# GpSimd drains in the scatter stream of the first expert layer

**Profile.** One profiled execution on the slowest core, in us unless ns is written; L12 is line 12 of the kernel. 1 busy time (PEld: TensorE's weight loads), 2 busy tenths in 40 slices (PEclk: granted clock), 3 DMA queues, 4 the chain that ended last, 5 costly groups with the idle time before them and its releaser, 6 DMA issues. The chain is left out here.

```text
span 9588.8 us, 123266 instructions
## 1 busy us (share of the span) xinstructions
PE 6202.8 (65%) x26564; PEld 4687.7 (49%) x26565; DVE 4703.0 (49%) x10894; ACT 2951.3 (31%) x6917; POOL 5753.9 (60%) x6146
## 2 busy tenths in 40 slices
PE   8767777777777887885888655554444465454621
PEld 4345555565555676663887344443333343332311
DVE  6657777777777756775676311111111132121216
ACT  4344444444444411111222133333333311110100
POOL 2255555555555501777775777777777666666662
PEclk9889898989889898887999777777677787777765
DMA  3366666666666633332766344443333341221115
GB/s 132 111 202 185 182 188 184 184 187 187 184 185 188 180 93 112 91 91 79 200 196 179 107 120 118 120 118 101 100 101 100 96 129 41 43 45 37 44 29 172
DMA packets 668184, 1232.84 MB, mean 129 GB/s; under 512 B 168780, under 2 KB 417024, under 8 KB 667891
## 3 DMA queue, kind: packets, MB, share of 16 engines
q0 software_dynamic: 296176, 717.44, 27.5%
q1 hardware_dynamic: 344261, 473.72, 15.9%
q10 hardware_dynamic: 27580, 39.79, 1.2%
HBM read 1087.91 MB, written 150.62 MB: 129 GB/s over the span
## 5 line engine op out<-in xcount | busy, mean ns | idle before, releaser
L970 POOL DMA_INDIRECT e_kv<-KV,e_idx x1712 | 1622.6, 948 | 1216.2 <-PE e_psA L1087 695.4
L2558 POOL DMA_INDIRECT s_x<-XN,s_idx x1712 | 1622.8, 948 | 589.6 <-issue 500.8
L2616 PE MATMUL s_psA<-s_x,s_oh 128*128 128x257 f32 x1712 | 664.3, 477 | 1113.2 <-DMA s_x<-XN,s_idx 1018.9
L2958 POOL DMA_INDIRECT t_g<-G,t_idx x1024 | 1008.7, 985 | 480.8 <-issue 479.3
L2653 DVE TENSOR_TENSOR NS<-s_psA,NS 128x257 f32 x856 | 364.5, 426 | 1743.6 <-PE s_psA L2617 1743.4
L1646 POOL DMA_INDIRECT SD<-o_pay,o_pos x880 | 936.0, 1064 | 325.7 <-issue 269.3
L1071 PE MATMUL e_psQ<-QA,e_oht 128*128 x3424 | 991.5, 440 | 136.6 <-issue 78.9
L2616 PEld LDWEIGHTS s_psA<-s_x,s_oh 128*128 128x128 f32 x1712 | 403.2, 243 | 1225.6 <-issue 1153.2
L1071 PEld LDWEIGHTS e_psQ<-QA,e_oht 128*128 128x128 f32 x3424 | 713.1, 216 | 274.6 <-issue 157.0
L3091 PE MATMUL t_psH<-t_xT,t_w 128*128 128x512 f32 (+1 forms) x832 | 377.9, 616 | 680.6 <-ACT t_H L3076 567.6
L2617 PE MATMUL s_psA<-s_x,s_oh 128*128 128x257 f32 x1712 | 625.1, 452 | 0.0
(11 more groups left out here) (593 smaller groups left out, 11471.8 us busy)
## 6 DMA issues: line engine op xcount, KB each, us to landing
o_dbf<-DBF SPq DMA_DIRECT2D x128, 512.0 KB
f_w<-in_L_ffn_Wd_dram SPq DMA_DIRECT2D x57, 1024.0 KB
e_relb<-REL SPq DMA_DIRECT2D x107, 512.0 KB, 4.5
o_dlo<-DLO SPq DMA_DIRECT2D x128, 256.0 KB
e_kv<-KV,e_idx POOLq DMA_INDIRECT x1712, 3.7
s_x<-XN,s_idx POOLq DMA_INDIRECT x1712
YD<-t_y ACTq DMA_DIRECT2D x50, 512.0 KB, 2.7
h_yt<-YD SPq DMA_DIRECT2D x10, 2560.0 KB
```

The lines of the kernel that those rows point to most:

```text
L970: pool.indirect_dma_start(kv[:, s, t, :], None, k.KV, bass.IndirectOffsetOnAxis(ap=idx[:, s, t:t + 1], axis=0)).then_inc(kv_in[s][g], 16)
L2558: pool.indirect_dma_start(x[:, s, t, 0:C], None, k.XN2, bass.IndirectOffsetOnAxis(ap=idx[:, s, t:t + 1], axis=0)).then_inc(x_in[s], 16)
L2616: pe.matmul(psA[:, u % 4, 0:C + 1], oh[:, o, 2 * u, :], x[:, s, 2 * u, :], start=True, stop=False)
L2958: pool.indirect_dma_start(g[:, s, j, :], None, k.G, bass.IndirectOffsetOnAxis(ap=idx[:, s, j:j + 1], axis=0)).then_inc(g_in[s], 16)
```

**Starting point.**

- Time, median of 3 runs (lowest to highest): 9579.4 us (9573.47 to 9582.55)
- Time of the profiled execution, and its span: 9590.4 us, 9588.8 us
- Busy: PE, DVE, ACT, POOL: 65%, 49%, 31%, 60%
- Edge scatters (L1646), first and last start: 3785.6 us, 5180.6 us
- Edge scatters: number, busy, mean, median: 880, 936.0 us, 1064 ns, 972 ns
- 4200 to 4400 us (groups): PE, DVE, POOL busy; PE clock: 165.86, 158.38, 150.86 us; 0.85
- 4900 to 5100 us (tiles): PE, DVE, POOL busy; PE clock: 174.37, 141.30, 154.90 us; 0.97

**Task.**

```python
def _L0_ffn_ref(x, W1, b1, Wg, bg, Wd, bd):
    xf = x.reshape(-1, orig_shape[-1])                   # 6250 x 256, layer-normed before
    H = jax.nn.gelu(xf @ W1 + b1, approximate=False)     # hidden 1024
    probs = jax.nn.softmax((H @ Wg + bg) / TEMP, axis=-1)
    assign = jnp.argmax(probs, axis=-1)
    for e in range(Wd.shape[0]):
        y = H @ Wd[e] + bd[e]
        sel = (assign == e)[:, None]
        out = out + jnp.where(sel, probs[:, e:e + 1] * y, 0.0)
```

**Change tried.**

`pool.drain()` is an instruction of GpSimd's own stream; the engine goes on to the next instruction when those before it are complete. One is put ahead of the scatters of blocks 0, 2 and 4 of each group (30 in all). One more is put at the beginning of each of the 57 tiles' turns, ahead of the result scatter of tile j-2.

```diff
@@ -1958,6 +1958,8 @@
                     if n == 2 and more:
                         power(g + 1)
                     if n < BG - 1:
+                        if n % 2 == 0:
+                            pool.drain()
                         sort.pool_step(pool, *group_place(g, n))
             groups(pool, body)
             pool.wait_ge(zeroed, 16)
```

**Outcome.** Run time went up by 2.5%.

The changed kernel took 9819.4 us (median of 8 runs, 9813.0 to 9828.5) against 9581.1 us before (median of 8, 9573.5 to 9585.4). The ratio is 1.025, 95% interval 1.0238 to 1.0261, so it is slower by 238 us. The profiled execution has a span of 9811.9 us.

The account below looks back on a forecast made before the run. GpSimd's issue of indirect DMAs was taken to set the pace in groups and tiles. The sum was 9579 + 122 (tiles) + 54 (groups) = 9755 us, 1.8% slower, with a range of 9690 to 9800 us.

Parts of the forecast that it names:

- GpSimd sets the pace: In tiles and groups, GpSimd's rate of issuing indirect DMAs bounds the time; other engines' added slack gives nothing back.
- the price of 2.55 us per drain: Attention-stage gap between gathers grows from 0.30 to 2.85 us at a drain; 2.55 us each was taken for scatters.
- The sum for the tiles: In the tiles, 48 of 57 drains lie on the path at 2.55 us each, adding 122 us.
- 54 us for 30 drains: In the groups, 30 drains at 2.55 us make 77 us, partly taken up by idle time, counted as 54 us.
- 23 us of idle time: In the groups, GpSimd lost 12.4 and 10.6 us to VectorE's queue, which would take up part of the drains.
- the range: Whole kernel 9690 to 9800 us, for drains of 1.7 to 3.2 us among scatters and groups hiding more or less.
- The rival: Drains clear work piled up behind GpSimd's scatters; 81 us come off, giving 9498 us; faster by over 0.2% had chance 0.05.

**Why the prediction was right and wrong.**

**The main cause.** The kernel takes 9819 us in place of 9581 because GpSimd issues indirect scatters almost without a break through this whole stage, in the groups (its first part, three drains in each of ten groups) as in the tiles (its second part, one drain in each of 57 turns). Each of the 87 drains holds that stream until the scatters before it have landed and for some time more. At 48 drained places of the tiles the gap ahead of the next scatter is 3.35 us where it was 0.30: 1.39 us of lag (from the end of the last scatter's GpSimd row to its last semaphore write in the DMA records) and 1.95 us behind it. With every drain doubled the stage, from the first edge scatter to the last result scatter, took 1692.0 us against 1692.7 us, so the price is not work of the drain that repeats. With the drains of the tiles alone the kernel took 144 us more than the kernel before. With no drain at all, and a plain semaphore wait for the scatters' landings in the tiles, it took 147 us more.

**Right: GpSimd sets the pace, and the drains are not hidden.** The prediction read this from the gaps between the tiles' scatters, none over 0.3 us, although the page calls GpSimd only 60% busy. The tiles' period grew from 12.2 to 15.2 us, by the drained gap of 3.35 us less the usual 0.30. TensorE and VectorE gave nothing back.

**Wrong: the price of 2.55 us per drain.** This is the step that failed. The price was read in the attention stage, where the same drain stands among gathers, and was taken over to the scatters. A drain held GpSimd until the indirect DMAs before it had landed and not only been issued, so its gap holds the lag of the last landing, and that differs from stage to stage. Among the gathers, at the place that the prediction read, the lag is 1.2 us and the gap 2.85 us. Among the tiles' scatters, with the DMA engines 52% busy where they are 20% busy in the attention stage (8300 to 9000 us), the mean gap is 3.35 us, so 3.05 us a drain. The sum for the tiles was 48 x 2.55 = 122 us; the stretch grew by 139.9 us, and by 7 and 3 us at its two ends.

**Wrong in size: the groups.** The prediction had 54 us for 30 drains: 77 us less 23 us of idle time that they would fill. The stretch grew by 84.3 us, and both terms missed: a drain cost more than 2.55 us, and only some 12 us of idle time were taken up. At the 29 drained places the gaps between one scatter and the next grew from 29.3 to 121.8 us in all, which is 3.2 us each, net of the idle time that they replaced. Most dear are those ahead of block 4 (3.1 to 56.3 us over ten places), where the scatters lag by 3.9 to 4.9 us in eight of the ten groups. Of the idle time, 9.2 us stand ahead of the second block of all, which waits for VectorE with or without drains. Some 8 us at the beginnings of groups did vanish in the drains, and 4.3 us at the end ahead of the node scatters. With the measured 48 x 3.05 = 146 us for the tiles and 84 us for the groups the sum would have been 9581 + 146 + 84 = 9811 us.

**Too narrow: the range.** It let a drain cost 1.7 to 3.2 us, and the measured 3.05 us in the tiles and 3.2 us net in the groups lie at the upper end of that. But 78 drains at 3.2 us, less the 23 us, already give 9579 + 250 - 23 = 9806 us, over the stated 9800, and nothing was added for groups that hide less. With nothing hidden the same price gives 9829 us.

**The rival fell.** The strongest way to a faster kernel was that the drains clear a pile of work behind GpSimd for next to nothing and take the scatters' mean of 1064 ns down to the median. There is a pile, as the lags show, but the drain waits for it, and the mean scatter afterwards took 1070 ns.

**Where the lag comes from.** In a kernel that leaves out seven of the eight slices of the expert's weight load in the tiles, the lag ahead of a drain fell from 1.39 to 0.75 us and the drains' surplus from 238 to 184 us, while the same kernel without drains took 9582 us. The Trainium skill, page "DMA: Bandwidth & Descriptors", section "Issuing engines are not separate DMA queues", says that DMAs started by ScalarE, SyncE and GpSimd run on the same 16 DMA engines and interleave there. The trace agrees: ahead of block 4 of eight groups the scatters lagged by 3.9 to 4.9 us while 0.95 to 1.2 MB of other queues were moved, and ahead of that of the last two groups by 0.8 us while 0.07 MB were. Without a drain this lag costs GpSimd nothing, since it issues on.

**What the drain costs beside the landing.** The trace also has the time of each semaphore event, which comes 0.4 to 1.1 us behind the last write in the DMA records. Measured from that event, most of what looked variable is gone:

| Place | End of row to last semaphore event | From there to the next DMA's start |
|---|---|---|
| tiles, one drain (48) | 2.20 us | 1.15 us (standard deviation 0.04) |
| tiles, one drain, thin weight loads (48) | 1.16 us | 1.15 us (0.04) |
| tiles, two drains (48) | 2.15 us | 1.22 us (0.04) |
| tiles, a semaphore wait and no drain (48) | 2.94 us | 0.26 us (under 0.01) |
| groups, one drain between two scatters (20) | 2.92 us | 1.48 us (0.07) |
| attention stage, the old drains, medians (62) | 1.45 us | 1.40 us |

So a drain waits for the landings' semaphore events, as a plain wait does, and then takes 1.15 us in the tiles where the plain wait takes 0.26. The thin loads shortened only what comes ahead of the event. That a plain wait cost as much in total (147 us against 144) is a coincidence of sizes: it restarts 0.9 us sooner behind the event, but its events came 0.7 us later.

**Still open.** What the drain does in its own 1.15 us, why that is 1.48 us in the groups and 1.40 us in the attention stage, and why the events came later with the plain wait was not tried. Drains ahead of the groups' odd blocks in place of the even ones were expected to save 20 to 40 us, and the kernel took 9820 us as before: the lag ahead of the drained places was 1.6 us, where the same places without drains had 1.0. Why the lag follows the drains is only argued: VectorE's steps release both the scatters and the next loads.

**What to carry to other kernels.**

In this kernel a drain on GpSimd was a wait for the landing of the indirect DMAs issued before it. Price one by the lag of landings at the place where it shall stand, while the bulk loads of that stage run, and not by a drain in another stage. Look also at what a range allows: put its own end values into the sum. GpSimd set the pace here while it was shown as 75 to 77% busy (151 and 155 of 200 us): look for gaps that are all as short as an issue, 0.30 us here.

**What the runs showed of the hardware.**

- An explicit drain of GpSimd held its next indirect DMA until 1.15 us (standard deviation 0.04) after the last semaphore event of the scatters before it, or 1.95 us (0.18) after their last write in the DMA records. A second drain behind it added 0.07 us. A semaphore wait in its place let the next DMA start 0.26 us after the event.
- A scatter of 128 x 8 bytes landed 0.75 us after its GpSimd row ended at the least, and up to 5.5 us after it beside bulk loads (the changed kernel), while GpSimd went on at one scatter in 1.27 us. Its row shows nothing of this lag.
- In the slower tiles TensorE's granted clock was 0.87 in the mean, where it had been 0.96, and the same matmuls took 591 us in place of 518 us. GpSimd, which sets the pace there, waited for none of them.
